# Graph kernel: one-hot matrices built eight steps at a time in four buffers, and three f32 products of zeros in every dense step

## The edit

The walk's one-hot matrices are built eight steps at a time, by twice as many VectorE comparisons of half the size, into four buffers that together hold what the two held before. VectorE may now build a half block once TensorE has made the first two steps of the half block three before it. TensorE waits for matrices at every eighth step. In each dense step TensorE also multiplies, three times, a 128 x 128 matrix of zeros (f32, a view of `zero16`) by 192 columns of zeros and adds the result into the 192 unused columns of a sums bank; these products stand between the scores of step n+1 and the sums of step n and wait for nothing. The clearing of the sums banks at the start of a chunk now covers all 512 columns of each.

```diff
--- before.py
+++ after.py
@@ -54,6 +54,7 @@
     SNAP = WB // 2
     HC = HEADS * HS + 2 * HEADS
     STEPS = NB // FB * NB
+    IDLE = 3
     RGROUPS = ((0, 1), (2, 3), (4,))
     AW = 400
     NA = NR // AW
@@ -140,7 +141,7 @@
         with stage() as span:
             w_pad = sb("w_pad", [P, 3, P], F32, span)
 
-            vals = sb("vals", [P, WBLOCKS, 4, WB, 2], BF16, span)
+            vals = sb("vals", [P, 2 * WBLOCKS, 4, SNAP, 2], BF16, span)
             stair = sb("stair", [P, P], BF16, span)
             rank_i = sb("rank_i", [P, 640], I32, span)
             rank = sb("rank", [P, 640], F32, span)
@@ -169,7 +170,7 @@
                 g_f = sb("g_f", [P, 4, 4], F32, part)
                 shift_i = sb("shift_i", [P, 7], I32, part)
             with stage() as part:
-                hot = sb("hot", [P, 2, 4, WB, P], BF16, part)
+                hot = sb("hot", [P, 4, 4, SNAP, P], BF16, part)
                 held = sb("held", [P, 4, 2, SNAP, P], F32, part)
         with stage() as span:
 
@@ -332,6 +333,8 @@
         s_fin = sem("s_fin")
         s_out = sem("s_out")
 
+        zero32 = zero16[:].bitcast(F32)
+
         def heads(ap):
             return ap.rearrange("p (h c) -> p h c", h=HEADS)
 
@@ -666,13 +669,15 @@
             with pe.Fori(0, WBLOCKS // 2) as i:
                 for k in range(2):
                     blk = i * 2 + k
-                    pe.wait_ge(s_hot, blk + 1)
                     for t in range(WB):
+                        if t % SNAP == 0:
+                            pe.wait_ge(s_hot, 2 * blk + t // SNAP + 1)
                         x = t % 2
-                        back = (k, t - 2) if t >= 2 else (1 - k, t - 2 + WB)
+                        at = 2 * k + t // SNAP
+                        back = (at, t % SNAP - 2) if t % SNAP >= 2 else ((at - 1) % 4, t % SNAP - 2 + SNAP)
 
                         pe.wait_ge(s_snap[x], SNAP * blk + t // 2 + 1)
-                        for kk, tt in (back, (k, t)):
+                        for kk, tt in (back, (at, t % SNAP)):
                             for h in range(2):
                                 last = nc.tensor.matmul(acc[:, x + t // 2 % 2 * 2, 0:P], hot[:, kk, 2 * h, tt, :], hot[:, kk, 2 * h + 1, tt, :],
                                                         start=False, stop=False, skip_group_check=True)
@@ -718,11 +723,14 @@
             def chunk(c, last):
                 pe.wait_ge(s_tot, c + 1)
                 for half in range(2):
-                    nc.tensor.matmul(psV[:, half, :], zero16[:, 0:P], zero16[:, 0:FC // 2], start=True, stop=False,
-                                     skip_group_check=True)
+                    nc.tensor.matmul(acc[:, 6 + half, :], zero16[:, 0:P], zero16[:], start=True, stop=False, skip_group_check=True)
                 for b in range(NB):
                     if not (last and b == NB - 1):
                         scores(c + (b + 1) // NB, (b + 1) % NB)
+
+                    for _ in range(IDLE):
+                        nc.tensor.matmul(acc[:, 6, FC // 2:], zero32[:, 0:P], zero32[:, 0:512 - FC // 2], start=False, stop=False,
+                                         skip_group_check=True)
                     sums(c, b)
 
             for x in range(2):
@@ -1187,25 +1195,26 @@
             by_step = vals[:].rearrange("p b (h s) t two -> p s h b t two", s=2)
 
             def twice(ap):
-                return ap.rearrange("p (b t) -> p b t", t=WB).unsqueeze(3).to_broadcast([P, WBLOCKS, WB, 2])
+                return ap.rearrange("p (b t) -> p b t", t=SNAP).unsqueeze(3).to_broadcast([P, 2 * WBLOCKS, SNAP, 2])
 
             for h in range(2):
                 link(nc.vector.tensor_scalar(by_step[:, 0, h], twice(pick[:, h, :]), -1.0, 200.0, ALU.max, ALU.min))
                 link(nc.vector.tensor_copy(by_step[:, 1, h], twice(got[:, h, :])))
 
-            link(nc.vector.memset(hot[:, 1, :, WB - 2:WB, :], 0.0))
+            link(nc.vector.memset(hot[:, 3, :, SNAP - 2:SNAP, :], 0.0))
             dve.sem_inc(s_prep, 1)
             with dve.Fori(0, WBLOCKS // 2) as i:
                 for k in range(2):
                     blk = i * 2 + k
-                    for x in range(2):
-
-                        dve.wait_ge(s_step[x], SNAP * blk + SNAP + 1)
-                    nc.vector.tensor_tensor(hot[:, k].rearrange("p r t (j two) -> p (r t) j two", two=2),
-                                            stair[:].rearrange("p (j two) -> p j two", two=2).unsqueeze(1)
-                                            .to_broadcast([P, 4 * WB, P // 2, 2]),
-                                            vals[:, bass.ds(blk, 1)].rearrange("p b r t two -> p (b r t) two").unsqueeze(2)
-                                            .to_broadcast([P, 4 * WB, P // 2, 2]), ALU.is_equal).then_inc(s_hot, 1)
+                    for half in range(2):
+                        for x in range(2):
+
+                            dve.wait_ge(s_step[x], SNAP * blk + SNAP // 2 * (half + 1) + 1)
+                        nc.vector.tensor_tensor(hot[:, 2 * k + half].rearrange("p r t (j two) -> p (r t) j two", two=2),
+                                                stair[:].rearrange("p (j two) -> p j two", two=2).unsqueeze(1)
+                                                .to_broadcast([P, 4 * SNAP, P // 2, 2]),
+                                                vals[:, bass.ds(2 * blk + half, 1)].rearrange("p b r t two -> p (b r t) two").unsqueeze(2)
+                                                .to_broadcast([P, 4 * SNAP, P // 2, 2]), ALU.is_equal).then_inc(s_hot, 1)
 
             dve.wait_ge(s_pe, len(G4))
             link(nc.vector.tensor_tensor(x_sb[:], x_sb[:], x_sb[:], ALU.add))
```

## What the kernel has to compute

```python
def _L0_gnn_ref(embeds, qW, kW, vW, rows, cols):        # rows = src, cols = dst: 100000 edges, 3125 nodes, 96 features
    q = (embeds[rows] @ qW).reshape(e, HEADS, dh)
    k = (embeds[cols] @ kW).reshape(e, HEADS, dh)
    v = (embeds[cols] @ vW).reshape(e, HEADS, dh)
    scores = jnp.clip(jnp.einsum('ehd,ehd->eh', q, k), -10.0, 10.0)
    exp_s = jnp.exp(scores)
    norms = jax.ops.segment_sum(exp_s, rows, num_segments=nvar)[rows]
    w = exp_s / (norms + 1e-08)
    res = jax.ops.segment_sum(w[:, :, None] * v, rows, num_segments=nvar).reshape(nvar, d)
    return embeds + res
...
x = _layernorm(x + _L0_gnn_ref(x, L0_gnn_qW, L0_gnn_kW, L0_gnn_vW, src, dst), axis=-1)
x = _layernorm(x + _L1_gnn_ref(x, edge_index, L1_gnn_W, L1_gnn_att_src, L1_gnn_att_dst, L1_gnn_bias), axis=-1)   # three GAT layers
```

## Baseline

| | before |
|---|---|
| time, median of 3 runs | 2459.25 us (2458.16 to 2460.01) |
| time of the profiled execution, its span | 2459.26 us, 2457.6 us |
| busy: PE, PE weight loads | 1635.5 us (67%), 931.7 us (38%) |
| busy: DVE, ACT, POOL | 1986.0 us (81%), 1573.3 us (64%), 619.9 us (25%) |
| granted TensorE clock, mean | 0.863 |
| walk: first and last product of `hot` | 314.7 us to 658.2 us |
| dense stage: first and last sums | 675.9 us to 1317.3 us |

### Its profile

The page is one execution under the profiler, slowest core; times in us unless marked ns, Lnnn a source line. Parts: engine busy times, 40 slices in busy tenths (PEclk is TensorE's granted clock), DMA queues, the critical chain, the costliest instruction groups (busy, mean ns, idle before and its releaser), DMA issues.

```text
span 2457.6 us, 44678 instructions
## 1 busy us (share of the span) xinstructions
PE 1635.5 (67%) x15780; PEld 931.7 (38%) x15780; DVE 1986.0 (81%) x1592; ACT 1573.3 (64%) x2163; POOL 619.9 (25%) x297
## 2 busy tenths in 40 slices
PE   2432566767588888888884656665666665676663
PEld 2322266666544444444442422333422333332232
DVE  9787588888688888888887199996299995399996
ACT  1110056666667777777774588885588884688883
POOL 1000000000012121111110046563066562056651
PEclk7655799999978887878786789999799998799998
DMA  1000035444465555555551022220022220122220
GB/s 36 0 0 0 0 155 202 189 196 196 168 113 97 96 98 93 98 92 97 96 97 19 22 71 77 72 78 21 22 84 77 72 78 9 42 74 76 76 72 20
DMA packets 220491, 195.55 MB, mean 80 GB/s; under 512 B 103494, under 2 KB 184518, under 8 KB 220352
## 3 DMA queue, kind: packets, MB, share of 16 engines
q1 hardware_dynamic: 138352, 173.13, 22.0%
q0 software_dynamic: 82000, 20.49, 8.7%
HBM read 104.69 MB, written 88.85 MB: 79 GB/s over the span
## 4 chain that ended last, share of the span: by engine, by line
DVE 50%; PE 25%; issue 15%; ACT 8%; SPq 1%; DVEq 1%; DMA 0%; ACTq 0%; POOL 0%; POOLq 0%
DVE chosen L1410 23%; DVE hot L1204 11%; PE acc L685 7%; PE acc L713 6%; DVE key L1117 4%; DVE wts L1244 3%; DVE key L1118 3%; ACT wts L935 3%; ACT wts L933 3%; PE acc L773 2%; PE acc L677 2%; PE acc L605 2%; PE acc L836 1%; PE acc L764 1%; PE acc L614 1%
## 5 line engine op out<-in xcount | busy, mean ns | idle before, releaser
L1410 DVE SCALAR_TENSOR_TENSOR chosen<-u_row,knee,acc 128x1664 f32<-128x1664 f32 (+1 forms) x450 | 807.1, 1872 | 17.3 <-ACT c_side L1034 15.4
L559 POOL TENSOR_TENSOR chosen<-chosen,c_side 128x1664 f32<-128x1664 f32 (+1 forms) x150 | 486.4, 3243 | 442.0 <-ACT chosen L1041 442.0
L836 PE MATMUL acc<-chosen,v_sb 128*32 128x384 f32 (+1 forms) x4800 | 444.6, 512 | 13.4 <-DVE chosen L1410 12.2
L532 POOL DMA_DIRECT2D counts<-cnt x125 | 122.4, 979 | 1179.4 <-DVE cnt L1233 975.6
L685 PE MATMUL acc<-qk_all 32*128 32x512 f32 x2000 | 344.6, 562 | 10.3 <-ACT wts L931 2.9
L1204 DVE TENSOR_TENSOR hot<-stair,vals 128x8192 bf16<-128x8192 bf16 x64 | 283.2, 4425 | 61.8 <-PE acc L677 61.2
L821 PE MATMUL acc<-ident,c 128*128 128x128 bf16 x1875 | 137.4, 227 | 279.1 <-DVE chosen L1410 249.8
L677 PE MATMUL acc<-hot 128*128 128x128 bf16 x4096 | 241.7, 220 | 106.4 <-DVE hot L1204 106.4
L1038 ACT ACTIVATE chosen<-u_row,neg_knee 128x1664 f32<-128x1664 f32 (+1 forms) x150 | 244.4, 1629 | 97.5 <-PE acc L836 97.5
L685 PEld LDWEIGHTS acc<-qk_all 32*128 32x128 f32 x2000 | 203.4, 227 | 222.7 <-issue 152.1
L713 PE MATMUL acc<-wts,v_sb 128*32 128x320 f32 x2000 | 222.6, 577 | 84.9 <-DVE wts L1244 84.9
(11 more groups left out here) (193 smaller groups left out, 1411.3 us busy)
## 6 DMA issues: line engine op xcount, KB each, us to landing
snaps<-held SPq DMA_DIRECT2D x128, 512.0 KB, 3.2
r_in<-snaps SPq DMA_DIRECT2D x626, 64.0 KB, 2.1
c<-counts SPq DMA_DIRECT2D x75, 416.0 KB, 3.2
c<-counts SPq DMA_DIRECT2D x75, 384.0 KB, 3.1
counts<-cnt POOLq DMA_DIRECT2D x125, 160.0 KB, 3.6
out_dram<-chosen SPq DMA_DIRECT2D x1, 1152.0 KB
edge<-in_src_dram SPq DMA_DIRECT2D x1, 390.6 KB
edge<-in_dst_dram SPq DMA_DIRECT2D x1, 390.6 KB
```

The source lines that it names most:

```text
L559: nc.gpsimd.tensor_tensor(out_w, out_w, c_side[:, n % 2, 0:w], ALU.mult).then_inc(s_pooled, 1)
L836: last = nc.tensor.matmul(acc[HS * h:HS * h + HS, q, 0:w], h_sb[:, b, HS * h:HS * h + HS], chosen[:, (n * HEADS + h) % WS, q * w:(q + 1) * w],
L1410: nc.vector.scalar_tensor_tensor(chosen[:, (n * HEADS + h) % WS, 0:w], u_row[:, h, GFROM[c] * P:GFROM[c] * P + w], knee[:, b, h:h + 1], ps ...
```

## Measured

Change in run time: -5.2%.

| | before | after |
|---|---|---|
| time, median | 2459.29 us (2458.16 to 2460.01) | 2331.5 us (2328.86 to 2334.73) |
| ratio, with its 95% interval | | 0.9481 (0.9465 to 0.9498) |
| span of the profiled execution | 2457.6 us | 2327.5 us |
| walk: first to last product of `hot` | 314.7 to 658.2 us, 343.5 us | 312.1 to 593.5 us, 281.4 us |
| dense stage: first to last sums | 675.9 to 1317.3 us, 641.4 us | 610.8 to 1187.1 us, 576.3 us |

The spans differ by 130.1 us: the walk gives 62.1 us, the dense stage 65.1 us, and the walk starts 2.6 us earlier. Its first matrices are ready after half a build, which can account for 2.1 us of that: TensorE's first wait for them was 2.24 us instead of 4.38 us. The GAT layers give nothing.

What follows compares the result with a forecast made beforehand. VectorE alone was to bound the walk, and TensorE the dense step at 4.8 us against VectorE's 4.65 us. The sum was 2459 - 54 (walk) - 29 (dense stage) = 2376 us, range 2342 to 2415 us.

Steps and rivals of the forecast that it cites:

- The walk: Walk: with four buffers VectorE alone sets the pace, 4.55 us a block instead of 5.39 us, 54 us off 64 blocks.
- The zeros keep the clock up: Dense stage: with the zeros TensorE's clock may stay at 2.4 GHz, so sums take about 1.3 us, not 2.36 us.
- The zeros fill the gap: Dense stage: the zeros fill TensorE's idle 1.04 us, after which its sums take 2.36 us instead of 1.28 us.
- The dense step at 4.87 us: Dense stage: TensorE needs 4.8 us, VectorE 4.65 us; 4.87 us with seams against 5.10 us, 29 us off 125 steps.
- The price of three products, 1.05 us: Dense step: one product of zeros of 192 columns costs TensorE about 0.35 us, three cost 1.05 us.
- The way to a slower kernel: Dense stage: clock keeps falling, zeros add 1.05 us a step, 131 us in all, about 2536 us; chance of slower 0.05.

## Afterwards

### Why the prediction had the direction right and the dense stage's size wrong

The prediction was 2376 us, 83 us faster, with 2342 us as its lower bound. The kernel took 2331.5 us, 127.8 us faster and below that bound. The main causes: in the dense stage TensorE's clock no longer falls to 1.2 GHz in every second step (its granted clock was 0.99 instead of 0.81), and in the walk VectorE no longer waits 0.97 us for TensorE in each block. With the three products of zeros alone the kernel took 2395.8 us instead of 2459.3 us; with the walk's half builds in four buffers alone it took 2394.5 us. The two gains, 63.5 and 64.8 us, add up to the whole within 0.5 us.

**The walk: right in its mechanism, 8 us short.** The prediction said that VectorE alone would set the pace, at 4.55 us a block instead of 5.39 us, and took 54 us off. VectorE did set the pace, at 4.40 us, and the walk lost 62.1 us. A further 2.6 us came from its earlier start, which the prediction did not have. The miss is the price of splitting a build. A build of 16 steps lasted 4.42 us and one of 8 steps 2.27 us, so two cost 0.12 us more by their durations; but they start 2.20 us apart when they run on end, and that overlap takes the extra cost back. With the half builds kept, but VectorE let only one build ahead of TensorE, the wait came back at each half block and the walk rose from 281 to 417 us. So the room to run ahead is the gain, not the smaller build. The Trainium skill, page "VectorE: DVE Perf Modes", in its section on the TRN2 errata, says that VectorE's operations on SBUF pay a fixed extra cost per instruction, not a factor. The two durations agree with a fixed part; the starts 2.20 us apart show that it was hidden here.

**The zeros keep the clock up: right.** The granted clock of the dense stage rose from 0.81 to 0.99. The sums took up to 2.36 us in about every second step before, and 1.28 us in all but four of the 125 steps after. In the changed kernel without its zeros the clock was 0.82 and the stage took 640.0 us. The Trainium skill, page "TensorE: Matmul & The Clock Gate", in "What's actually happening", says that "the default state is throttled, and activity releases the throttle." The trace agrees in direction: with more TensorE work in the step, the mean clock rose from 0.82 to 0.99.

**The zeros fill the gap: not needed.** The prediction let them fill the idle 1.04 us ahead of the sums, as if that gap brought the clock down. One product in place of three left 0.79 us of it idle, kept the clock at 0.98 and gave the same 2331.7 us. With the three products behind the sums 0.84 us stayed idle ahead of about every second set of sums, and the clock was again 0.98. Why a little work holds the clock stays open: no run separates how long the products are from their form (they use all 128 rows and columns, where the scores use 32 rows and the sums 32 columns at a time). What the zeros must not do is stand in front of work that others wait for: behind the sums they delayed the scores by 1.18 us, and the kernel took 2375.4 us.

**The dense step at 4.87 us: this is the step that failed.** The prediction took 29 us off the stage, and the stage lost 65.1 us. It let TensorE set the pace, with 4.8 us of work in a step. Two terms were too large. TensorE's scores were put at 2.45 us, from rows in which the clock was low for part of them; at 2.4 GHz they take 1.96 us. From start to start TensorE needs 1.21 us for the sums, 1.89 us for the scores and 1.07 to 1.18 us for three products, about 4.2 us, so VectorE sets the pace. And VectorE's pace was put at 4.65 us by adding its durations, and then raised to 4.87 us for TensorE and seams; it is 4.49 us. VectorE's operations overlap a little at their ends, so their starts give the pace. The kernel before already showed it, where VectorE ran from one step's last operation to the next one's without a wait:

```profile
700.15 1.49 DVE L1244 SCALAR_TENSOR_TENSOR wts<-wts,cnt 128x1280 f32<-128x1280 f32 x1 [0.17 <-ACT wts L935]
...
704.65 1.48 DVE L1244 SCALAR_TENSOR_TENSOR wts<-wts,cnt 128x1280 f32<-128x1280 f32 x1
```

These starts are 4.50 us apart. Near the starts of the chunks the kernel before also had steps wholly at 2.4 GHz:

```profile
816.88:825.86 8.98, 6.57 (x65) 3.56 (x65) 8.73 (x9) 8.05 (x8) 1.73 (x2) 1.00 0.52 94
```
```profile
821.37 1.28 PE L713 MATMUL acc<-wts,v_sb 128*32 128x320 f32 x16 [1.05 <-DVE wts L1244]
...
825.86 1.28 PE L713 MATMUL acc<-wts,v_sb 128*32 128x320 f32 x16 [1.32 <-DVE wts L1244]
...
830.41 1.45 PE L713 MATMUL acc<-wts,v_sb 128*32 128x320 f32 x16 [1.38 <-DVE wts L1244]
```

They come 4.49 and 4.55 us apart with no zeros in them, and idle stretches of 1.05 and 1.32 us were followed by sums of 1.28 us. So the pace that the stage can have stood in the trace before, and so did idle stretches after which the clock did not fall. Over the whole stage the starts of two sums were 5.17 us apart on average before (641.4 us in 124 steps) and 4.65 us after (576.3 us): 0.52 us saved in a step, where the prediction had 0.23 us.

**The price of three products, 1.05 us: close.** With six products in a step TensorE set the pace, and the six held the sums back by 2.15 us, 1.07 us for three. Three products behind the sums held the scores back by 1.18 us.

**The way to a slower kernel did not come.** It needed a clock that kept falling with the zeros in the way. Six products cost time in another way: the clock stayed at 0.98, but TensorE needed 5.25 us a step, and the kernel took 2428.9 us, 97 us of the gain gone.

### What to carry to other kernels

Where the granted clock swings inside a stage that repeats every few microseconds, look at how long a step takes in the stretches at 2.4 GHz: that is what the stage may have, and here it stood in the trace of the kernel before at 4.5 us a step. A few idle products held the clock there. Put them into a wait that exists, try one before three, and keep them from delaying work that another engine waits for. Take the pace of an engine from start to start of the same operation, not from the sum of its durations.

### What the runs showed of the hardware that was not expected

- Idle stretches alone do not tell whether the clock falls. In the walk before TensorE idled 1.65 us in each 5.39 us and the clock was 0.99. In the walk whose builds could not run ahead it idled 1.31 us in each 3.27 us and the clock was 1.00. In the dense stage without zeros it idled 1.31 us in each 4.49 us for several steps at full clock, and then the clock fell. With one full-array product of zeros in a step it idled 0.79 us and the clock held at 0.98.
- Falls came in a chain. In the kernel before and in the one without zeros, once the clock had fallen in the middle of a chunk, it fell again in about every second step to the chunk's end, so the steps took about 5.1 us although single ones ran at 4.49 us. That each late step brings the next fall would explain it, but no run shows it.
- The shown duration of a group of products is longer than the time by which it holds its successor back. Twelve records of zeros (two for each f32 product) were shown with 2.22 us and held the sums back by 2.15 us; sums shown with 1.28 us held the next scores back by 1.21 us.
